# A transformer block in one kernel: the orders of all five engines made anew, with 20 instead of 25 warm-up products

## The diff under test

All five lists are written anew; the tasks are the same, with five products fewer in the first warm-up. On TensorE tasks of one tile shape stand together more often, `mx` beside `sc`, and neighbours more often use different strips. `xv.0` (half of the normalized input) goes ahead of `st.1` on VectorE, `fl.7` stands in the place of the four `wu.1` products, and the four `ct` go behind the last `pv`. The wait of `ui` names the right `hu` for an order of `hu` that differs from that of `ui`.

```diff
--- before.py
+++ after.py
...
-WARM_UP = (25, 4, 3)
+WARM_UP = (20, 4, 3)
...
 PE_ORDER = """
-wu.0@1 xt.0@3 wu.1@5 qk.1@3 xt.1@6 qk.0@4 su@01 qk.2@6 sm.0@3 sm.1@2 vm.0@4 gt.3@3 sq.1.0@6 sq.0.0@1 gt.1@2 gt.0@0
-mx.0.5@45 mx.0.3@23 sq.0.1@1 sm.2@6 mx.0.6@45 mx.0.7@01 sq.2.0@3 sq.0.2@6 sq.1.1@4 mx.0.8@23 mx.0.1@01 dn.2@5 up.0@6
-mx.0.4@45 mx.0.9@23 mx.0.0@01 sm.3@6 sq.1.2@5 dn.1@4 dn.3@3 vm.1@2 mx.1.7@01 mx.0.2@45 dn.0@6 sq.2.1@2 gt.2@5 mt.0@3
-mx.1.3@01 sq.1.3@6 mx.1.1@45 mx.1.6@01 sq.2.2@2 sq.2.3@3 mx.1.0@45 up.1@6 mx.1.8@01 mx.1.5@23 sc.0.1.0@45 up.2@6
-sc.0.0.0@45 mx.1.9@23 fl.0 fl.1 mx.1.2@01 sc.0.0.1@45 sq.0.3@6 sc.0.2.1@23 mx.1.4@45 sc.0.1.1@01 pv.0.0 mx.2.8@01
-mx.2.3@45 up.3@6 sc.0.2.0@23 mx.3.2@01 mt.1@6 pv.0.1 sc.0.3.0@45 mx.2.4@23 sc.0.4.1@01 wu.2@6 sc.0.3.1@45 fl.6
-mx.2.9@01 mx.2.5@23 sc.0.4.0@45 fl.4 fl.3 pv.0.2 mx.2.7@01 sc.1.0.0@45 pv.0.3 sc.1.0.1@23 mx.2.0@45 sc.1.1.1@01
-ac.0@6 mx.2.2@23 mx.2.6@45 sc.1.2.1@01 fl.5 pv.0.4 sc.1.1.0@01 mx.2.1@23 pv.1.0 sc.1.3.0@45 sc.1.3.1@01 mx.3.0@23
-fl.7 mt.2@5 ac.1 sc.1.2.0@01 mx.3.6@23 sc.1.4.1@45 fl.2 pv.1.1 sc.1.4.0@01 mx.3.5@45 pv.1.2 mx.3.3@23 sc.2.0.0@01
-sc.2.1.0@45 pv.1.3 sc.2.1.1@23 mx.3.7@01 pv.1.4 mx.3.4@45 sc.2.0.1@01 sl.0.1@2 sl.0.0@3 mx.3.9@45 sc.2.2.0@01 pv.2.0
-mx.3.1@23 mx.3.8@45 sc.2.2.1@01 pv.2.1 ac.3 sc.2.3.0@23 sc.2.4.0@45 mt.3@0 ac.2 ac.8.1 sc.2.3.1@01 pv.2.2
-sc.2.4.1@23 pv.2.3 sc.3.0.0@45 sc.3.0.1@01 ac.8.0 pv.2.4 sc.3.1.0@23 sc.3.2.1@45 sc.3.1.1@01 pv.3.0 sc.3.4.0@23
-sc.3.2.0@01 pv.3.1 sc.3.3.0@45 sc.3.3.1@01 pv.3.2 ct.0@3 ct.2@2 sc.3.4.1@01 pv.3.3 ct.3@5 pv.3.4 ct.1@2 ac.6
-sl.1.1@0 sl.1.0@2 ac.5 ac.7 ac.9.1 ac.9.0 ac.4
+wu.0@6 xt.0@6 fl.7 qk.1@6 vm.0@0 xt.1@1 su@23 qk.0@1 qk.2@6 sm.0@2 gt.0@3 dn.0@6 sq.1.0@1 sm.1@0 sq.0.0@3 dn.1@1
+mx.0.7@23 mx.0.6@45 sm.3@0 dn.2@6 sq.2.0@1 mx.0.5@23 sq.2.1@6 mx.0.8@01 mx.0.3@45 mx.0.0@23 sq.1.1@6 sq.0.1@0 vm.1@1
+mx.0.4@45 mx.1.6@23 mx.0.1@01 sq.2.2@6 sm.2@4 mx.1.8@01 mx.0.2@45 mx.0.9@23 gt.3@6 gt.1@0 dn.3@1 sq.0.2@2 mx.1.0@45
+mx.1.5@01 gt.2@3 wu.1@2 mx.1.3@01 mx.1.7@23 mt.0@6 sq.2.3@4 sq.1.2@5 sq.1.3@0 mx.1.4@23 up.0@6 fl.1 mx.1.1@45
+sc.0.1.0@01 mx.1.9@23 up.1@6 mx.1.2@01 sc.0.0.1@45 fl.3 sq.0.3@6 sc.0.0.0@23 mx.2.9@45 mx.2.8@01 up.2@6 sc.0.2.0@23
+sc.0.1.1@45 fl.4 mt.1@6 fl.5 mx.3.2@01 sc.0.2.1@23 pv.0.0 mx.2.3@45 sc.0.3.0@23 pv.0.1 mx.2.0@01 sc.0.3.1@23
+sc.0.4.0@45 pv.0.2 sc.0.4.1@23 mx.2.1@01 mx.2.6@45 up.3@6 sc.1.0.1@23 mx.2.5@01 pv.0.3 mx.2.7@45 sc.1.0.0@23 wu.2@6
+sc.1.2.0@01 mx.2.2@23 sc.1.1.1@45 ac.0@6 fl.0 mx.2.4@01 sc.1.2.1@45 sc.1.1.0@23 pv.1.0 mx.3.0@45 sc.1.3.1@01 mx.3.6@23
+pv.0.4 mt.2@0 pv.1.2 mx.3.7@45 sc.1.4.0@23 sc.1.4.1@01 ac.3 mx.3.3@23 sc.1.3.0@45 sc.2.0.0@01 pv.1.1 mx.3.5@45
+sc.2.1.0@23 pv.1.3 mx.3.4@01 sc.2.1.1@23 pv.1.4 sc.2.0.1@45 mx.3.8@23 sl.0.1@0 sl.0.0@1 mx.3.9@45 sc.2.4.0@23 pv.2.0
+mx.3.1@01 sc.2.3.0@23 sc.2.4.1@45 fl.6 ac.1 mt.3@4 pv.2.1 sc.2.2.1@01 sc.2.2.0@45 sc.2.3.1@23 fl.2 ac.2 sc.3.2.0@01
+pv.2.2 sc.3.2.1@45 sc.3.0.0@23 sc.3.0.1@01 pv.2.4 pv.2.3 sc.3.3.1@45 sc.3.3.0@23 ac.8.1 ac.8.0 sc.3.4.0@01 sc.3.4.1@45
+pv.3.2 sc.3.1.1@23 sc.3.1.0@01 pv.3.0 pv.3.4 pv.3.3 pv.3.1 ct.2@0 ct.1@1 sl.1.0@2 ct.3@3 sl.1.1@0 ct.0@2 ac.6 ac.5
+ac.9.1 ac.7 ac.9.0 ac.4
 """
 
 ACT_ORDER = """
-ld.5 ld.3 sb Xt.0 pk Xt.1 pq Su qc.2 c0.1 Sm.0 c0.0 Vm.0 Sm.1 ea.1.0 ea.0.0 Sg.3 Sg.1 Sg.0 c0.2 ea.0.1 Sm.2 ea.2.0
...
+ld.5 ld.3 Xt.0 pk sb Xt.1 Su pq qc.2 c0.1 Vm.0 Sm.0 Sg.0 c0.0 ea.1.0 Sd.0 Sm.1 ea.0.0 c0.2 Sd.1 Sd.2 Sm.3 ea.2.0
...
 DVE_ORDER = """
-z0 vy st.0 st.1 xv.0 xv.1 rp.1 sw.1 rv.1 rp.0 sw.0 rv.0 v1.1 v1.0 tp.0 sw.2 tp.1 bs.0 mr.0.5 mr.0.3 mr.0.6 mr.0.7
...
+z0 vy st.0 xv.0 st.1 xv.1 rp.1 sw.1 rv.1 rp.0 sw.0 v1.1 rv.0 tp.0 v1.0 sw.2 tp.1 mr.0.7 bs.0 mr.0.6 bs.1 mr.0.5 mr.0.8
+mr.0.3 zs.0 mr.0.0 mr.0.4 mr.0.1 mr.1.6 mr.1.8 mr.0.9 mr.0.2 tp.2 kp.0.0 ng.0 mr.1.5 mr.1.0 mr.1.3 mr.1.7 lo.0 tp.3
...
 POOL_ORDER = """
-sz iz pm e8 iw rs.0 k8 rs.1 q8 xo.0 xo.1 vz rq.2 ss.0.0 cd.0 ra.2 df.0 w1.2 cd.1 ss.0.1 ss.0.2 rb hu.0 cd.2 df.1
...
+sz pm e8 rs.0 k8 rs.1 xo.0 q8 vz rq.2 iz iw cd.0 xo.1 ra.2 w1.2 cd.1 df.0 ss.0.0 df.1 ss.0.1 ss.0.2 bi.0 ss.0.3 cd.3
...
+UPS = [t[1] for t in ACT_TASKS if t[0] == "ui"]
...
                     m = rank("ui", f)
                     if m > NUP:
-                        w.wait_ge(done["hu"], m - NUP)
+                        w.wait_ge(done["hu"], rank("hu", UPS[m - 1 - NUP]))
                     else:
                         w.wait_ge(done["xt"], NC)
```

More of the change, by code:

```diff
@@ L128 @@
+pv.3.2 sc.3.1.1@23 sc.3.1.0@01 pv.3.0 pv.3.4 pv.3.3 pv.3.1 ct.2@0 ct.1@1 sl.1.0@2 ct.3@3 sl.1.1@0 ct.0@2 ac.6 ac.5
+ac.9.1 ac.7 ac.9.0 ac.4
 """
 ACT_ORDER = """
-ld.5 ld.3 sb Xt.0 pk Xt.1 pq Su qc.2 c0.1 Sm.0 c0.0 Vm.0 Sm.1 ea.1.0 ea.0.0 Sg.3 Sg.1 Sg.0 c0.2 ea.0.1 Sm.2 ea.2.0
-ea.0.2 ea.1.1 Sd.2 ui.0 ea.1.2 Sm.3 Sd.1 Vm.1 Sd.3 Sd.0 ea.2.1 Sg.2 Mt.0 be.0 ea.1.3 ea.2.2 be.2 ea.2.3 ln.0 ui.1
-ex.0.1.0 be.1 ui.2 ex.0.0.0 we.0.0 ex.0.0.1 ea.0.3 ex.0.1.1 ex.0.2.1 be.3 ln.2 we.0.1 ui.3 ex.0.2.0 Mt.1 ln.1 we.0.2
@@ new lines @@
+ea.2.1 be.0 ea.1.1 ln.0 ea.0.1 Vm.1 we.0.0 we.0.1 we.0.2 Sm.2 ea.2.2 Sg.1 Sd.3 ea.0.2 Sg.2 Sg.3 Mt.0 ea.2.3 be.1
+ea.1.2 ea.1.3 ui.0 ex.0.1.0 ui.1 ex.0.0.1 ea.0.3 ex.0.0.0 we.0.3 ui.2 ex.0.2.0 ln.1 ex.0.1.1 Mt.1 ex.0.2.1 be.3 be.2
+we.1.0 ex.0.3.0 we.1.1 ex.0.3.1 ex.0.4.0 ex.0.4.1 we.1.2 ln.2 ui.3 ex.1.0.1 we.1.3 ex.1.0.0 ex.1.2.0 ex.1.1.1 ex.1.2.1
+ex.1.1.0 ex.1.3.1 Mt.2 we.2.0 we.2.1 ex.1.4.0 ex.1.4.1 ln.3 ex.1.3.0 ex.2.0.0 ex.2.1.0 we.2.2 ex.2.1.1 Yc.0.1 Yc.0.0
+ex.2.0.1 yl.0.0 ye.0.0 yl.0.1 ex.2.4.0 we.2.3 we.3.0 ex.2.4.1 ex.2.3.0 Mt.3 ye.0.1 we.3.1 ex.2.2.1 ex.2.2.0 ex.2.3.1
@@ L139 @@
+ex.3.2.0 we.3.2 ex.3.2.1 ex.3.0.0 ex.3.0.1 ex.3.3.1 ex.3.3.0 ex.3.4.0 we.3.3 ex.3.4.1 ex.3.1.1 ex.3.1.0 Yc.1.0 Yc.1.1
+yl.1.0 yl.1.1 ye.1.0 ye.1.1
 """
 DVE_ORDER = """
-z0 vy st.0 st.1 xv.0 xv.1 rp.1 sw.1 rv.1 rp.0 sw.0 rv.0 v1.1 v1.0 tp.0 sw.2 tp.1 bs.0 mr.0.5 mr.0.3 mr.0.6 mr.0.7
-tp.2 mr.0.8 mr.0.1 mr.0.4 bs.1 mr.0.9 mr.0.0 tp.3 bs.2 mr.0.2 ng.0 mr.1.7 bs.3 mr.1.3 lo.0 mr.1.1 mr.1.6 zs.0 mr.1.0
-zs.2 mr.1.5 mr.1.8 mr.1.9 mr.1.2 kp.0.0 mr.1.4 zs.1 ng.1 mr.2.8 mr.2.3 zs.3 mr.3.2 lo.1 kp.0.1 mr.2.4 kp.0.2 mr.2.9
@@ L145 @@
-mr.2.5 mr.2.7 kp.0.3 mr.2.0 kp.1.0 mr.2.2 mr.2.6 mr.2.1 kp.1.1 ng.2 mr.3.0 ci.0 lo.2 kp.1.2 kp.1.3 mr.3.6 mr.3.5
-mr.3.3 kp.2.0 ci.1 mr.3.7 mr.3.4 kp.2.1 mr.3.9 kp.2.2 mr.3.1 mr.3.8 ng.3 kp.2.3 yd.0.1 ci.2 lo.3 kp.3.0 kp.3.1
-yd.0.0 kp.3.2 kp.3.3 ci.3 ge.0 ge.2 ge.3 ge.1 yd.1.1 yd.1.0 Ot
+z0 vy st.0 xv.0 st.1 xv.1 rp.1 sw.1 rv.1 rp.0 sw.0 v1.1 rv.0 tp.0 v1.0 sw.2 tp.1 mr.0.7 bs.0 mr.0.6 bs.1 mr.0.5 mr.0.8
+mr.0.3 zs.0 mr.0.0 mr.0.4 mr.0.1 mr.1.6 mr.1.8 mr.0.9 mr.0.2 tp.2 kp.0.0 ng.0 mr.1.5 mr.1.0 mr.1.3 mr.1.7 lo.0 tp.3
@@ L148 @@
+mr.1.4 kp.0.1 mr.1.1 mr.1.9 mr.1.2 bs.3 ng.1 mr.2.9 zs.1 mr.2.8 kp.0.2 kp.0.3 bs.2 mr.3.2 lo.1 mr.2.3 kp.1.0 mr.2.0
+zs.2 kp.1.1 mr.2.1 mr.2.6 mr.2.5 mr.2.7 mr.2.2 kp.1.2 mr.2.4 kp.1.3 ng.2 mr.3.0 ci.0 mr.3.6 zs.3 lo.2 kp.2.0 mr.3.7
+ci.1 mr.3.3 kp.2.1 mr.3.5 mr.3.4 mr.3.8 mr.3.9 kp.2.2 mr.3.1 ng.3 lo.3 kp.2.3 yd.0.0 ci.2 yd.0.1 kp.3.0 kp.3.1 kp.3.2
+kp.3.3 ci.3 ge.2 ge.1 ge.3 ge.0 yd.1.0 yd.1.1 Ot
 """
 POOL_ORDER = """
-sz iz pm e8 iw rs.0 k8 rs.1 q8 xo.0 xo.1 vz rq.2 ss.0.0 cd.0 ra.2 df.0 w1.2 cd.1 ss.0.1 ss.0.2 rb hu.0 cd.2 df.1
@@ L152 @@
-cd.3 df.2 df.3 bi.0 hu.1 hu.2 ss.0.3 bi.2 hu.3 bi.1 hs.0.1 ss.1.0 ss.1.1 hs.0.2 ss.1.2 hs.0.3 ss.1.3 bi.3 ss.2.0
-hs.1.1 ss.2.1 ss.2.2 cl.0 hs.1.2 ss.2.3 hs.1.3 ss.3.0 cl.1 hs.2.1 ss.3.1 hs.2.2 ss.3.2 ss.3.3 hs.3.1 hs.2.3 hs.3.2
-cl.2 hs.3.3 cl.3
+sz pm e8 rs.0 k8 rs.1 xo.0 q8 vz rq.2 iz iw cd.0 xo.1 ra.2 w1.2 cd.1 df.0 ss.0.0 df.1 ss.0.1 ss.0.2 bi.0 ss.0.3 cd.3
+ss.1.0 hs.0.1 hu.1 hu.0 cd.2 bi.1 df.3 df.2 ss.1.1 ss.1.2 ss.1.3 ss.2.0 hs.0.2 hu.3 rb hs.1.1 hs.0.3 bi.2 ss.2.1
+ss.2.2 hs.1.2 cl.0 ss.2.3 hs.1.3 ss.3.0 hs.2.1 cl.1 bi.3 ss.3.1 hu.2 ss.3.2 hs.3.1 ss.3.3 hs.3.2 hs.2.2 hs.2.3 hs.3.3
@@ L155 @@
+cl.2 cl.3
 """
 SP_ORDER = """
-ld.0 ld.1 ld.2 ld.6 ld.4 ld.9 lm ld.7 ld.8 ld.10 ld.11 nr.0.0 nr.0.1 nr.1.1 nr.1.0 nr.2.1 nr.2.0 nr.3.0 nr.3.1 so
+ld.0 ld.1 ld.2 ld.6 ld.4 ld.9 lm ld.7 ld.8 ld.10 ld.11 nr.0.1 nr.0.0 nr.1.0 nr.1.1 nr.2.1 nr.2.0 nr.3.0 nr.3.1 so
 """
```

## The computation

```python
xn = _layernorm(x)                                  # x: 4 x 1024 x 128
q, k, v = jnp.split(xn @ Wqkv, 3, axis=-1)          # 16 heads of 8
Q, K = _apply_rope(Q, cos, sin), _apply_rope(K, cos, sin)
scores = jnp.einsum('bhqd,bhkd->bhqk', Q, K) / math.sqrt(Dh)
attn = softmax(where(causal, scores, min))
y = (attn @ V) @ Wproj
# feed-forward: a gated MLP ...
mlp = silu(xn @ Wg + bg) * (xn @ Wu + bu) @ Wd + bd
# ... and 512 experts, of which each of 4 retrieval heads picks 8 by product keys
sim = jnp.einsum('btphn,hkpn->pbthk', (xn @ Wq).reshape(b, t, 2, H, 64), keys)
scores, idx = top 8 of the sums of the two top-8 lists
w = silu(xn @ down_embed[idx]) * softmax(scores)
out = x + y + mlp + einsum(w, up_embed[idx])
```

## Baseline

| | before |
|---|---|
| median of 3 runs (lowest to highest) | 117.51 us (117.21 to 117.75) |
| the profiled execution's own time | 117.37 us |
| span of its slowest core (of 8: 114.6 to 115.6) | 115.6 us |
| TensorE products busy | 109.0 us, 94% |
| VectorE busy | 92.5 us, 80% |
| ScalarE busy | 79.6 us, 69% |
| GpSimd busy | 62.8 us, 54% |
| TensorE's share of the chain that ended last | 80% |
| granted TensorE clock of this core, mean | 1.00 |

### One profiled run, no edit

One profiled execution on the slowest core, in us unless ns is written; L12 is line 12 of the kernel. 1 busy time (PEld: TensorE's weight loads), 2 busy tenths in 40 slices (PEclk: granted clock), 3 DMA queues, 4 the chain that ended last, 5 costly groups with the idle time before them and its releaser, 6 DMA issues.

```text
span 115.6 us, 3064 instructions; the slowest of 8 cores (114.6 to 115.6 us)
## 1 busy us (share of the span) xinstructions
PE 109.0 (94%) x1258; PEld 64.4 (56%) x1258; DVE 92.5 (80%) x186; ACT 79.6 (69%) x132; POOL 62.8 (54%) x94
## 2 busy tenths in 40 slices
PE   5988799899999999999999999999999999999980
PEld 2434466446566556454465765745556856476980
DVE  5665988999999879899999999998899998023321
ACT  4435448585425786698898886889798889974500
POOL 8366539489651300543599472786769599800000
PEclk9999999999999999999999999999999999999999
DMA  1999970000000000000000000000000000000002
GB/s 46 219 299 295 298 279 9 0 0 9 0 3 0 0 9 3 0 6 0 0 6 6 0 6 0 0 11 0 0 6 0 5 9 0 6 0 0 6 0 91
DMA packets 2494, 4.69 MB, mean 41 GB/s; under 512 B 432, under 2 KB 1072, under 8 KB 2480
## 3 DMA queue, kind: packets, MB, share of 16 engines
q1 hardware_dynamic: 2064, 3.84, 10.4%
q10 hardware_dynamic: 416, 0.66, 2.7%
HBM read 4.17 MB, written 0.26 MB: 38 GB/s over the span
## 4 chain that ended last, share of the span: by engine, by line
PE 80%; DVE 10%; DMA 5%; ACT 1%; issue 1%; SPq 0%
PE ybank L1081 15%; PE banks L1050 10%; PE banks L1014 9%; PE banks L999 9%; PE banks L1116 8%; DMA pT<-in_x 5%; PE banks L1032 4%; DVE parts L832 3%; PE banks L951 3%; PE banks L1061 3%; PE banks L976 3%; PE banks L955 2%; DVE pmax L844 2%; PE banks L953 2%; PE banks L1097 2%; PE ybank L932 2%
## 5 line engine op out<-in xcount | busy, mean ns | idle before, releaser
L844 DVE TENSOR_REDUCE pmax<-banks 128x2 f32<-128x1024 f32 (+1 forms) x40 | 47.7, 1219 | 4.1 <-PE banks L1032 2.0
L697 ACT ACTIVATE pT<-banks 128x896 f32<-128x896 f32 (+1 forms) x40 | 36.0, 936 | 5.3 <-PE banks L1061 5.0
L574 POOL TENSOR_TENSOR ssum<-sim 128x512 f32<-128x512 f32 x16 | 18.5, 1161 | 11.4 <-DVE wsum L879 11.4
L1081 PE MATMUL ybank<-pT,vaug 128*32 128x512 f32 (+7 forms) x256 | 19.8, 413 | 0.0
L1014 PE MATMUL banks<-ks,qs 24*128 24x512 f32 (+2 forms) x96 | 17.6, 435 | 0.2 <-DVE pmax L844 0.2
L1050 PE MATMUL banks<-qs,ks 26*128 26x64 f32 (+7 forms) x128 | 17.4, 353 | 0.0
L879 DVE SCALAR_TENSOR_TENSOR wsum<-ssum,best,wsum 128x512 f32<-128x512 f32 x16 | 16.4, 1035 | 0.0
L1050 PEld LDWEIGHTS banks<-qs,ks 26*128 26x128 f32 x128 | 9.7, 182 | 8.5 <-ACT pT L697 4.0
L1014 PEld LDWEIGHTS banks<-ks,qs 32*128 32x128 f32 (+1 forms) x96 | 7.7, 182 | 8.3 <-issue 3.4
L999 PE MATMUL banks<-xnT,ffn_in 128*128 128x512 f32 x24 | 12.3, 614 | 0.0
L740 ACT ACTIVATE wsum<-ssum,wbias 128x512 f32<-128x512 f32 x16 | 11.5, 719 | 1.0 <-POOL ssum L574 0.9
(11 more groups left out here) (115 smaller groups left out, 181.5 us busy)
## 6 DMA issues: line engine op xcount, KB each, us to landing
ffn_in<-in_ffn_in SPq DMA_DIRECT2D x1, 768.0 KB, 9.2
ffn_out<-in_ffn_out SPq DMA_DIRECT2D x1, 640.0 KB, 9.6
pT<-in_x SPq DMA_DIRECT2D x2, 256.0 KB, 4.5
pT<-in_rope ACTq DMA_DIRECT2D x1, 512.0 KB, 7.9
pT<-in_rope SPq DMA_DIRECT2D x1, 512.0 KB, 9.8
simw<-in_simw SPq DMA_DIRECT2D x1, 384.0 KB, 7.9
res<-in_own SPq DMA_DIRECT2D x1, 256.0 KB, 9.6
out<-res SPq DMA_DIRECT2D x1, 256.0 KB, 2.0
```

The costliest lines, as they stand in the source:

```text
L574: g.tensor_tensor(ssum[:, m % NSS, :, :], s[:, h, 0:XI].unsqueeze(2).to_broadcast([P, XI, NKEYS]), s[:, RH + h:RH + h + 1, :].to_broadcast ...
L697: a_.activation(pT[:, q % NPT, heads[0]:heads[-1] + 1, 0:cols.shape[2]], cols, ACT.Exp, scale=SCALE)\
L844: v.tensor_reduce(dst, pair(("mx", h, k)).rearrange("p b (s w) -> p b s w", w=wd), axis=AX.X, op=ALU.max).then_inc(out_sem, 1)
L1081: ins = t_.matmul(ybank[VS * j:VS * (j + 1), q0:TQ], vaug[:, kt, v0:v0 + VS], pT[:, q % NPT, j, at:at + TQ - q0], start=task == PV_FIRST[s ...
```

## Forecast, written ahead of the run

TensorE, busy 94% of the span, was taken as the bound, with VectorE close behind. Savings of 1.5, 1.8 and 1.0 us made 4.3 us, of which 2.2 us was let through: 115.3 us, 8 in 10 between 113.4 and 117.3 us.

## On the chip

The kernel now needs 1.3% less time.

The changed kernel takes 116.0 us (115.84 to 116.12) against 117.59 us before: a ratio of 0.987, 95% interval 0.984 to 0.990, so 1.6 us less. The forecast was 115.3 us. All these runs are fast ones, but two of four and five of six runs of the two kernels with the old list, further down, are slow ones (one die over 1% longer than the other at a lower clock), so that their medians, 130.32 and 127.84 us, compare with 131.0 and 127.6 us in the fast runs alone.

What follows compares the result with a forecast made beforehand.

Steps and rivals of the forecast that it cites:

- Changes of tile shape: TensorE's list: about 86 changes become 74; 12 fewer at 0.15 us each, worth 1.8 us.
- The start: Kernel start: first half normalized ahead of second half's statistics, first transposes about 1 us sooner, warm-up replaced; 1.5 us.
- The five warm-up products: First warm-up on TensorE: the five products lie in front of a wait, worth nothing by themselves.
- Two score tasks over each other: TensorE's score tasks in different strips overlap, 0.50 us holding both; about three such places won, 1.0 us.
- Half of it comes through: Middle: VectorE nearly full and zero products hide TensorE's waits, so 2.2 us of 4.3 us comes through.
- The strongest way to the other side: New VectorE and GpSimd orders and work piled behind the last exponential make TensorE wait: 118.3 us; chance of slower 0.11.

## Looking back

### Why the total was right and three of its steps were not

**The main cause of the gain is TensorE's list: 12 fewer changes of tile shape.** A change is a step in the list between products on the whole 128x128 array, 32-row score products and 32-column `pv` products (weights times values). With five products of zeros moved so that the new kernel has 84 changes instead of 74 it takes 117.20 us; with the same five moved and 74 kept, 116.04 us. That is 0.116 us for a change; 12 of them make 1.4 us. Between the first score product and the end of the last the new kernel is 1.4 us shorter than the old (87.2 against 88.6 us), and its measured time is 1.6 us shorter. With 84 changes that stretch is 88.4 to 88.6 us again, although the lists of the other engines are the new ones. The Trainium skill (TensorEngine Tiling (Array Packing), Key Properties) says that changing the tiling mode drains TensorE; the traces agree as far as each change costs time. From start to next start, a gate or down product takes 0.86 us in a run of full-array products, a gate or up product 0.96 us behind a score task, and an up product between two score tasks 1.06 us; a `pv` task takes 0.78 us in front of another and 0.89 us in front of score products.

The price is shown, its share in the total is worked out. Each added pair of changes in that experiment also parted two score tasks in different 32-row strips, which can run over each other, so the 0.116 us holds some lost overlap. On its chip the old kernel took 118.06 us: the new one with 84 changes is still 0.9 us faster than the old with 86, and two changes make only 0.2 us of that; the rest of that difference is not accounted for.

**Changes of tile shape, 1.8 us forecast: right in kind, almost a third too large.** The counts, 86 and 74, are those of the lists. The price of 0.15 us each was taken as a bit over half of 0.27 us, the difference between the pieces of a selection behind score products (0.50 us) and in a run (0.23 us); the runs say 0.116 us. The pieces mislead: from its start to the next task's start that whole selection task takes 0.81 us, and the one behind it, in the run, 0.70 us.

**The start, 1.5 us forecast: nothing.** The forecast had the first transposes start about 1 us sooner, with the first half of the input normalized ahead of the second half's statistics, and took "the second transposes come a little later in return" lightly. In cores where the second input had come in time, the first transposes start 3.9 us after the first input is read instead of 4.0 us: the normalization now waits for GpSimd's reciprocal root instead. Only where the second input came late was there about 1 us to win (4.9 us in the old profile's slowest core). The second transposes came 1.1 us later, because the second half's statistics and its reciprocal root now follow the first normalization (second normalization ends 12.54 us instead of 10.40 us). The own queries need both halves. From the first read of the input to the first score product it is 18.8 us, against 18.5 us in the old cores that did not wait for the second input, and up to 19.7 us in those that did. With the old order of these tasks put back into the new kernel the time was 115.77 us against 116.0 us. The five warm-up products stood ahead of a wait, and giving them nothing fits: TensorE stood for 1.41 us before the first transposes. But with 20 of them and the old order one core stood for 1.98 us, and its granted clock fell to 0.73 for some microseconds; that run took 117.32 us.

**Two score tasks over each other, 1.0 us forecast: not in this form.** It was read off a pair that took 0.50 us together. In that pair the first task makes scores for the maxima (`mx`) and has no masked products. Where the first one has its own masked products behind it, two tasks in different strips take 0.86 us in the new kernel. Pairs of which the second starts within 0.06 us of the first are 9 in the old trace and 4 in the new, five fewer where three more were forecast. The count of strips alone, without the order of the products, was the error. A smaller gain may be there: neighbouring score tasks in the same strips fell from 11 to 7, and those in different strips rose from 32 to 39. One score task takes 0.49 us behind a neighbour in its own strips and 0.44 us behind one in others; four times 0.05 us would be 0.2 us, an estimate that no run separates from the changes of shape.

**"Half of it comes through" because VectorE is nearly full: wrong as a rule.** The cost of a tile change came through whole, while 1.07 us of zeros taken out of the middle changed the time by nothing that could be measured (115.97 against 116.0 us). It depends on the place. Most of these zeros stand where a bank is awaited, and there TensorE's time is free; elsewhere it sets the end, although VectorE is busy 9.7 of 10 us between 50 and 60 us. (Over the whole kernel VectorE's same tasks even took 6.1 us less than before; the forecast had its work unchanged.) The forecast took 4.3 us and halved it; what TensorE's list lost was near 1.4 us, and it came through nearly whole. That the total, 115.3 us, lay close to 116.0 us is luck: the two errors cancelled.

**The strongest way to the other side, new waits, is real but did not happen here.** Behind the first score product TensorE is idle for 0.2 us in the new kernel, as in the old. The new order also has other banks and another order of tasks; that these spare it the waits is likely, not shown. The same grouping without them was ruinous: the old kernel with one lone up product moved away from between two score tasks of the same banks took 127.8 us against 117.7 us, with ten tasks moved (73 changes) 130.3 us.

What stays open is the rest of the sum. The new list has three more products of zeros behind the first score product (four of warm-up came, one other left). From start to next start, its score tasks take 0.7 us less in all, the `pv` tasks 0.5 us less, and the output sums, the coefficient transposes and the transposes of the maxima 0.3 us less each; against that the zeros take 0.3 us more and the projections and selections 0.4 us more. So 2.1 us were won and 0.7 us given back, and only the net 1.4 us equals 12 changes at 0.116 us. The rest of what was won and what was given back was not taken apart.

### What to carry to other kernels

Count changes of tile shape in the order of TensorE's products, and price one by an experiment that adds some with work that does nothing; here it is 0.12 us, with some lost overlap in it. But a task that stands alone between two others that use the same banks fills the time in which these are emptied: group only where the next task has free banks, and look at each place by its releaser. A control by moving tasks must keep their banks free too.

### What the runs showed of the hardware that was not expected

With one task moved that had covered the emptying of two banks, TensorE waited about 1 us more in a stretch where it had hardly been idle. Behind that wait the granted clock of some cores went from 1.00 to 0.50 for about 25 us. In such a core TensorE's list ended 11 us late, against 1.8 us in the cores that kept 1.00 with the same wait. In the stretch ahead of the fall TensorE was busy 2.99 of 4 us.

Counted from the first score product, the products' starts repeat within 0.06 us from core to core (median 0.03 us), so that the lateness of one list against another can be followed task by task; that told a wait of 1.91 us at one bank from ten changes of 0.12 us.
